# Attention block on one core: an aligned TensorE loop, a lead of 32 maxima, two relu places a side in the start, and statistics in pairs

**Profile.** How to read it: one execution, slowest core, us unless ns; L and a number is a source line. 1 busy time by engine, 2 the same in 40 slices (tenths; PEclk the granted TensorE clock), 3 DMA queues, 4 the chain that set the end, 5 groups by cost and what they waited for, 6 DMA issues and landing times.

```text
span 2888.5 us, 61156 instructions
## 1 busy us (share of the span) xinstructions
PE 2809.5 (97%) x17860; PEld 1148.5 (40%) x17860; DVE 2336.4 (81%) x4578; ACT 2462.0 (85%) x2955; POOL 939.0 (33%) x845
## 2 busy tenths in 40 slices
PE   8899999999999999999999999999999999999996
PEld 4434343433434334343443434334343433434331
DVE  6788888888888888888888888888888888888840
ACT  4788888888888888888888888888888888888896
POOL 4304333242343314333242343314333242343001
PEclk8599999999999999999999999999999999999898
DMA  7111121121211121121121211121121121221111
GB/s 140 59 37 56 64 62 35 61 65 58 64 61 51 47 69 54 65 64 33 61 68 54 64 65 49 45 69 54 65 67 30 61 68 54 65 68 36 39 55 38
DMA packets 78637, 167.75 MB, mean 58 GB/s; under 512 B 28547, under 2 KB 32646, under 8 KB 76326
## 3 DMA queue, kind: packets, MB, share of 16 engines
q1 hardware_dynamic: 78374, 164.19, 18.9%
HBM read 36.71 MB, written 17.83 MB: 19 GB/s over the span
## 4 chain that ended last, share of the span: by engine, by line
PE 74%; issue 11%; DVE 9%; POOL 1%; DVEq 1%; POOLq 0%; ACT 0%; ACTq 0%
PE value_ps L606 27%; PE ring L628 27%; PE score_ps L592 13%; DVE mx L953 7%; PE score_ps L672 1%; PE score_ps L657 1%; PE score_ps L649 1%; PE score_ps L674 1%; PE score_ps L659 1%; PE score_ps L661 1%; POOL fin L1091 1%; DVE stats L978 1%; DVE excess L929 0%; PE ring L637 0%; DVE mx L929 0%
## 5 line engine op out<-in xcount | busy, mean ns | idle before, releaser
L801 ACT ACTIVATE probs<-score_ps 128x1024 f32<-128x1024 f32 x2048 | 1991.8, 1024 | 244.7 <-PE score_ps L592 239.4
L953 DVE TENSOR_REDUCE mx<-ring 128x1 f32<-128x512 f32 x2940 | 1890.7, 684 | 220.6 <-PE ring L628 219.0
L628 PE MATMUL ring<-kstack,qstack 48*128 48x512 f32 x3430 | 1189.3, 475 | 18.8 <-DVE mx L953 12.0
L606 PE MATMUL value_ps<-probs,vones 128*32 128x512 f32 x8192 | 1095.8, 607 | 0.8 <-ACT probs L801 0.3
L628 PEld LDWEIGHTS ring<-kstack,qstack 48*128 48x128 f32 x3430 | 488.6, 184 | 1099.9 <-DVE mx L953 1057.8
L592 PE MATMUL score_ps<-qstack,kstack 51*128 51x512 f32 x4096 | 839.9, 417 | 8.7 <-ACT probs L801 5.6
L929 DVE CUSTOM_DVE_ANT_0 excess<-ring,excess 128x512 f32<-128x512 f32 x534 | 369.2, 691 | 201.2 <-PE ring L628 186.1
L592 PEld LDWEIGHTS score_ps<-qstack,kstack 51*128 51x128 f32 x4096 | 399.2, 187 | 130.0 <-ACT probs L801 66.9
L1091 POOL TENSOR_TENSOR dense<-dense,affine 128x512 f32<-128x512 f32 x128 | 164.3, 1284 | 865.7 <-ACT dense L851 864.3
L817 ACT ACTIVATE excess<-ring 128x512 f32<-128x512 f32 x490 | 292.7, 597 | 8.0 <-PE ring L628 4.8
L606 PEld LDWEIGHTS value_ps<-probs,vones 128*32 128x32 f32 x8192 | 161.6, 108 | 323.0 <-issue 280.7
(11 more groups left out here) (93 smaller groups left out, 1474.2 us busy)
## 6 DMA issues: line engine op xcount, KB each, us to landing
qstack<-parts SPq DMA_DIRECT2D x768, 64.0 KB, 2.5
fin<-taken SPq DMA_DIRECT2D x256, 128.0 KB, 2.9
xin<-x SPq DMA_DIRECT2D x16, 1024.0 KB, 4.9
base_cur<-base_new SPq DMA_DIRECT2D x16, 1024.0 KB, 5.4
fin<-recip SPq DMA_DIRECT2D x32, 512.0 KB
out<-fin SPq DMA_DIRECT2D x32, 512.0 KB, 2.6
qstack<-proj SPq DMA_DIRECT2D x256, 12.0 KB
kstack<-base_cur SPq DMA_DIRECT2D x16, 128.0 KB, 6.2
```

The source lines that it names most:

```text
L606: mm = pe.matmul(value_ps[h4 * 32:(h4 + 1) * 32, :], vones[:, 2 * tp + c, hh * HALF + side * PAIRS + 2 * g + j, :, :], probs[:, q % 2 * GR ...
L628: pe.matmul(ps[:, :], qstack[nh][rows, pair, st * P:(st + 1) * P], keys, start=True, stop=True).then_inc(s_mm, 1)
L801: nc.scalar.activation(probs[:, q % 2 * GROUP + u % GROUP, :], score_ps[src][:, :], ACT.Exp, scale=EXP_SCALE).then_inc(s_probs, 1)
L953: nc.vector.tensor_reduce(most, src[:, :], AX.X, ALU.max).then_inc(s_mx, 1)
```

**Timings so far.**

| what | value |
|---|---|
| median of three runs | 2887.4 us |
| profiled execution, own time | 2890.34 us |
| profiled execution, span | 2888.5 us |
| mean granted TensorE clock | 0.979 |
| PE busy | 2809.5 us (97%) |
| DVE busy | 2336.4 us (81%) |
| ACT busy | 2462.0 us (85%) |
| chain that ended last: PE, issue, DVE | 74%, 11%, 9% |
| exponential, 128x1024, x2048: mean | 1024 ns; two in a row take 1.94 us |
| the eight DMAs of one row load, issue to issue end | 6.09 us |
| x(1), the load of the second batch, issued at | 89.88 us |
| first PE matmul of batch 1's transposes / end of POOL's work for it | 123.08 us / 123.04 us |

**Reference program.**

```python
def attention(queries, keys, values, ...):        # queries (16, 1024, 256), 16 heads of 16
    q = relu(queries @ Wq_w.T + Wq_b)
    k = relu(keys @ Wk_w.T + Wk_b)                # keys, values: (1, 1024, 256), one for all batches
    v = relu(values @ Wv_w.T + Wv_b)
    score = einsum('bhsd,bhtd->bhst', qh, kh) / sqrt(16)
    attn = softmax(score, axis=-1)                # needs the maximum of each of 1024 keys per row
    a = einsum('bhst,bhtd->bhsd', attn, vh)
    a = transpose(a, (0, 1, 3, 2)).reshape(q.shape)
    return a + queries

def ffn(x, weights, scale, bias):
    w = (weights >= 0.0) * 2.0 - 1.0
    return clip(einsum('bsi,oi->bso', x, w) * scale + bias, -100.0, 100.0)

xn = layernorm(x)                                 # float32 throughout
out = x + attention(xn, ...) + ffn(xn, ...)
```

**Patch.** It does six things. The start phase makes 32 tiles of maxima ahead in place of 48, so START has 40 entries, and every half step's maxima are complete four duos later; ROWS_DUO goes from 22 to 26, and the third gather of values is issued ahead of the row load. The start phase's relu has two places a side, taken in turn, and waits for the join two entries back. The start's statistics begin two entries earlier relative to the end of its first 32 entries. In the loop, the eight statistics are no longer taken one behind each of duos 15 to 22, but two in each of duos 15, 17, 19 and 21, ahead of the fourth and the seventh tile of the octet. The join waits for the relu first and for its matmul last. TensorE's loop begins at an address aligned to 256.

```diff
-        start_excess = [excess[:, :], probs[:, 4, 0:BANK]]
+        start_excess = [[excess[:, :], probs[:, 4, 0:BANK]], [probs[:, 5, k * BANK:(k + 1) * BANK] for k in range(2)]]
...
-        LEAD = 48
-        ROWS_DUO = 22
+        LEAD = 32
+        ROWS_DUO = 26
...
+        STATS_DUOS, STATS_AHEAD = (15, 17, 19, 21), (3, 6)
...
-        START_STATS = FIRST_ROWS + 5
+        START_STATS = FIRST_ROWS + 3
...
             half_step(0, 1, True, (0, 0), None, False, True)
+            if aligned:
+                eng.addr_align(256)
             with nc.Fori(1, NB - 1, engines=bass.OrderedEngineSet([eng.engine]), hint_back_edge=True) as b:
...
+                if att:
+                    gather(*att, 2)
                 if now:
                     load_rows(b, hh)
-                if att:
-                    gather(*att, 2)
...
-            run(pe, half_step)
+            run(pe, half_step, aligned=True)
...
-                    wait(act, s_mx, 2 * (j - 1) + side + 1)
+                    wait(act, s_mx, 2 * (j - 2) + side + 1)
                     act.wait_ge(s_mm, 2 * SIDES * j + side + 1)
-                    nc.scalar.activation(start_excess[side], ...)
+                    nc.scalar.activation(start_excess[j % 2][side], ...)
...
-                    join(ring[at[side]][:, :], start_excess[side], mx[:, hh, st, h, 1:2])
+                    join(ring[at[side]][:, :], start_excess[j % 2][side], mx[:, hh, st, h, 1:2])
...
-                dve.wait_ge(s_mm, b * 2 * TILES + hh * TILES + n + 1)
                 if joins_difference(n):
                     dve.wait_ge(s_relu, b * 2 * DIFFS + eased(hh, n))
+                    dve.wait_ge(s_mm, b * 2 * TILES + hh * TILES + n + 1)
                     join(src[:, :], excess[:, :], most)
                 else:
+                    dve.wait_ge(s_mm, b * 2 * TILES + hh * TILES + n + 1)
...
                         for n in itertools.chain(*maxima_of(d)):
+                            if prep and d in STATS_DUOS and n % 8 in STATS_AHEAD:
+                                statistics(b, *ROW_TILES[2 * STATS_DUOS.index(d) + STATS_AHEAD.index(n % 8)])
                             reduce_bank(b, hh, n, at)
...
-                    if prep and AGGREGATE_DUO - 8 <= d < AGGREGATE_DUO:
-                        statistics(b, *ROW_TILES[d - AGGREGATE_DUO + 8])
```

More of the change, by code:

```diff
@@ L300, in attention_block @@
         START_ROWS = FIRST_ROWS + 4
-        START_STATS = FIRST_ROWS + 5
-        assert START_ROWS < len(START)
+        START_STATS = FIRST_ROWS + 3
+        assert max(START_ROWS, START_STATS + 4) < len(START)
         def start_plan():
@@ L360, in place, with run @@
             return b, hh, g ^ other, 2 * g + i, st, th
-        def run(eng, half_step):
+        def run(eng, half_step, aligned=False):
             half_step(0, 1, True, (0, 0), None, False, True)
+            if aligned:
+                eng.addr_align(256)
             with nc.Fori(1, NB - 1, engines=bass.OrderedEngineSet([eng.engine]), hint_back_edge=True) as b:
@@ L867, in take_start_differences @@
                 for side in range(SIDES):
-                    wait(act, s_mx, 2 * (j - 1) + side + 1)
+                    wait(act, s_mx, 2 * (j - 2) + side + 1)
                     act.wait_ge(s_mm, 2 * SIDES * j + side + 1)
-                    nc.scalar.activation(start_excess[side], score_ps[j % 2][:, side * BANK:(side + 1) * BANK],
+                    nc.scalar.activation(start_excess[j % 2][side], score_ps[j % 2][:, side * BANK:(side + 1) * BANK],
                                          ACT.Relu).then_inc(s_relu, 1)
```

**Outcome.** The edit saved 1.3% of the run time.

The kernel after takes 2849.6 us (median of four runs, 2848.4 to 2850.6), the kernel before 2886.2 us. The ratio is 0.9873, with a 95% interval of 0.9859 to 0.9886: 36.6 us faster. Predicted were 2871 us, and 2862 to 2884 us.

A forecast was written before the change was run, and what follows sets the result against it. Bounds: a relu-join loop in the start; in the loop PE, or DVE in octets with two statistics. Sum: 2887 - 5 - 6 + 2 - 8 - 1 = 2869, plus 2 us allowance: 2871 us, range 2862 to 2884 us.

The forecast's parts named there:

- the order of the join's waits: In the loop, the join waiting for the relu first and its matmul last may give 1 us.
- the lead of 32: Start phase with four entries fewer, 6 us gained, and 2 us lost in the last half step; no term in the loop.
- the 2 us held back: Allowance on the whole sum for gains that don't reach the end: 2869 us raised to 2871 us.
- the statistics' places: In the loop, one of two statistics moves into DVE's idle 0.21 us before the join: 12 us at most, 8 taken.
- the second relu place: In the start, it opens the relu-join loop, so DVE's 1.3 us set the pace: 0.15 us over some 36 entries, 5 us.
- four entries: In the start phase, four entries fewer take away 4 x 1.5 = 6 us.
- 2 us lost at the end: In the last half step, four duos with maxima take 2.42 us each where two exponentials alone took 1.94: costs 2 us.
- both gains should arrive: The start's 5 and 6 us should arrive, since POOL work releasing the first transposes moves forward with the start's end.
- The alignment: At TensorE's loop, no time seen for it to win, since PE is nearly always busy there; no term in the sum.
- The way to the other side: Row load, eight DMAs of 6.09 us behind a gather, landing 1 us late in each of 31 half steps: about 2902 us.

**Why the prediction was right in its direction and 21 us short.**

The main cause of the 36.6 us is the loop's DVE work, about 22.8 us, 20 of them in fourteen half steps with statistics that went from 87.96 to 86.54 us; then a start 8.8 us shorter, and a stall of ScalarE behind the loop, worth 6 to 10 us, that went away. The prediction's sum forecast 16 us. Three of its steps failed: it gave the order of the join's waits 1 us, and it was worth 6.7; it put the lead of 32 at nothing in the loop, and together with the new places it was worth about 5; and it had no term for the stall. With the 2 us held back and 1.7 us more from the statistics' places these make up about the missing 21 us; start and end together gave 2 us less than forecast.

- **Statistics.** The prediction said that one of two statistics moves into the idle time ahead of the join and took 8 us for it. Right: the places alone, on the kernel before, gained 9.7 us, and putting the old ones back into the kernel after cost 9.8 us. An octet with two statistics went from 5.15 to 4.91 us. (There are 14 such half steps, not 15 as the prediction counted.)
- **The order of the join's waits.** It was given 1 us. This term was mis-sized: the old order put back cost 6.7 us. With the matmul waited for last the join starts 0.09 us sooner (DVE idle for 0.28 us ahead of it in place of 0.37 us), sixteen times in a half step, and a part of that reaches the time: 0.28 us in a half step with statistics and 0.23 us in one without; an octet with other TensorE jobs went from 6.40 to 6.31 us. The prediction had read only that DVE is idle for 0.32 us before the join, and not asked how much of it hangs on the order of the waits. Why the order matters is not shown.
- **The lead in the loop.** The sum had no term for it. Before, the maxima's split (0.28 us and four instructions of about 0.2 us) shared two octets with the statistics: 5.53 and 5.55 us. A lead of 32 puts it among the aggregates. Alone with the alignment, with the old places, it was worth only 0.15 us a half step. With the new places it was worth 0.35 us, 5 us in all: the half step took 87.17 us with the places alone, and 86.82 us in the kernel after with only the old order of waits. The octets show it: with the places alone the two with split and statistics took 5.52 and 5.21 us and the two behind them 4.96 each; with the lead as well the first two took 4.91 and 4.87 us and the two behind them, which then hold the split, 5.15 and 5.37 us. So the places free time only in octets that aren't full of something else.
- **The start.** Predicted were 5 us for the second relu place, 6 us for four entries and 2 us lost at the end. Measured: the entry fell from 1.50 to 1.22 us, more than the 1.35 us expected, and the first exponential came 12.0 us earlier, though PE now waits 1.4 us for the row load ahead of it. The relu place has 7.1 us of that (with one place it came so much later), the four entries 5.3 us (lead and alignment alone, on the kernel before). Behind it POOL's work ahead of the transposes (PE waits 4.7 us in place of 2.4 us) and the 1.3 us of empty instructions took about 3 us back, and 8.8 us were left. The end cost 1.6 us. So the sum was nearly right, 9 us to 7.2 us, but partly by luck: the relu place gave more than its term, and the prediction had said that both gains should arrive. The 8.8 us come from two profiles in which the granted clock came back equally late; profiles of the same two starts in which it came back early are 8.4 us apart.
- **The alignment.** This step was right in its number and wrong in its reasoning: "I see no time for the alignment to win, since PE is nearly always busy there". The kernel before has no such gap that an alignment could close, but the rest of the change cannot do without it. Without the alignment the changed kernel took 2889.5 us, 40 us more, slower than before: there TensorE's loop begins 19 instructions sooner, and behind the back edge PE stops after 18 instructions, for 1.1 to 1.9 us each of 13 times, with one instruction load more a trip, and in 7 of the 13 with the clock at 1.2 GHz behind it. The busy share of before could say nothing on that, since the code of before lay elsewhere. Had the alignment been left out of the diff, the same sum would have forecast a gain and the kernel would have lost 4 us.
- **The stall of ScalarE.** It was in the trace of before and I had not looked at that stretch: the page's row of clocks shows it, as an 8 among nines near its end. ACT stands still for 2.3 us in the first half step behind the loop, PE waits 1.8 us for it, and the clock falls. Against the 85.8 us of that half step without the stall it cost 9.8 us in the profile of before, and 5.8 and 6.4 us in two other profiles with the same ACT code. It went away where the start's code is shorter, also in a kernel that has no other part of the change than lead and alignment, and it moved and shrank to 0.9 us when only ACT's loop was aligned. So it hangs on the place of ACT's code. An instruction load begins about 1.5 us before ACT goes on in each of these stalls, so that ACT waits for its instructions there is well supported; which engine a load is for stands in no trace.
- **The way to the other side.** The prediction's danger was a row load that lands 1 us late in each of 31 half steps. It did not come in the loop; PE waited for the row load once, 1.4 us at the end of the start.

Single runs give 9.8 us for the places, 6.7 us for the order, 5.7 us for the relu place, and 8.5 us for lead and alignment on the kernel before. That is 30.7 of 36.6 us; the rest agrees with the 5 us of the interplay above, though such single gains need not add up.

**What to carry to other kernels.**

A long engine loop can be sensitive to where it begins (here 40 us for 19 instructions): whoever adds or removes instructions ahead of it should look at the gaps behind the back edge and at the loads a trip, in the kernel after and not in the kernel before, and align the loop when it pays, at a cost of about 0.07 us for each empty instruction here. A wait order is worth trying wherever one engine waits for two semaphores many times and sets the pace: wait first for what is always early (6.7 us here). Small work on a saturated engine belongs into its idle gap, and no two such pieces into the same stretch; and a short gap of TensorE is to be priced with the clock that it may lose. Whoever compares two profiles should also compare when the granted clock comes back: the same start was 2.4 us longer or shorter by it.

**What the runs showed of the hardware.**

- Two kernels that differ by 19 empty PE instructions ahead of the loop differ by 40 us: 11 or 12 instruction loads of 16,384 bytes in a trip of some 2660 recorded instructions, and in the second case a stop of 1.1 to 1.9 us behind the 18th instruction of the loop.
- A gap of about that length cost TensorE its clock in some trips and not in others: 1.59 us at 1594 us of the unaligned kernel left it at 1.00, 1.61 us at 1945 us was followed by a window at 0.50. In the profile of before a gap of 1.84 us was followed by 0.55 and 0.60 over 20 us; in a repetition of the same code 1.78 us cost 4 us less.
- Empty instructions from the alignment are executed: 19 of them took 1.3 us on PE, once, and 119 of them 4.6 us on ACT.
- DVE is idle for 0.28 or 0.37 us ahead of the same join, by the order of its two waits alone.
- Behind PE's wait for POOL at the end of the start the granted clock came back after 7.3 to 7.9 us in five profiles and after 12.7 to 13.9 us in the other five, also for the same code.
